# Final sum of a two-level mixture of experts: x1 and four of sixteen blocks summed by TensorE in PSUM

### What is the reference?

```python
def _moe_level(x, Wr, W1, b1, W2, b2, k):
    probs = jax.nn.softmax(jnp.einsum('bsd,de->bse', x, Wr), axis=-1)
    _, top_idx = jax.lax.top_k(probs, k)
    dispatch = jax.nn.one_hot(top_idx, probs.shape[-1], dtype=x.dtype).sum(axis=-2)
    xm = x[:, :, None, :] * dispatch[..., None]
    h = jax.nn.relu(jnp.einsum('bsed,edf->bsef', xm, W1) + b1)
    y = jnp.einsum('bsef,efd->bsed', h, W2) + b2
    return jnp.sum(y * probs[..., None], axis=2)

# x (2048, 256), adj (2048, 2048); levels of 4 and 8 experts, DFF 1024, top 2
x = x + gnn(layernorm(x), adj, W, b)                  # this sum is x1 in the kernel
h0 = _moe_level(layernorm(x), Wr0, W1_0, b1_0, W2_0, b2_0, 2)
x = x + _moe_level(h0, Wr1, W1_1, b1_1, W2_1, b2_1, 2)
```

### What does the change do?

Each of the eight PSUM banks now holds two blocks side by side, 512 columns of float32 (`bank_of`, `part_at`). TensorE first puts x1 into all eight banks, as eight products of the identity with two blocks of `x1_all`, and adds each block's correction on top, in the same accumulation. VectorE's step that added x1 goes away. Four blocks (3, 7, 8 and 12, `BY_PE`) leave VectorE: ScalarE makes diagonal matrices of their probabilities (`diag`, in the memory of `xr`), TensorE multiplies them by the two result rows and adds these in PSUM as well, and ScalarE copies the finished blocks out. VectorE takes the other twelve in two halves, and waits for a half's six corrections at once. The stores move from ScalarE's queue to SP's. TensorE's corrections no longer wait for VectorE to free a place.

```diff
--- before.py
+++ after.py
@@ -132,6 +132,7 @@
         cT_all = stage[:, 0, 0:NG * P]
         x1_all = R[:, EM * WSLOT:NSLOT * WSLOT].bitcast(F32).rearrange("p (j d) -> p j d", j=NB)
         p12 = sb("p12", [P, NB, 2])
+        diag = xr[:, :, :].rearrange("p b (r t) -> p (b r) t", t=P)
         stat = sb("stat", [P, 2, 6])
         mv = sb("mv", [P, 2, 2])
         rstd = sb("rstd", [P, 2])
@@ -266,6 +267,9 @@
         x1_back = sem("x1_back")
         corr_made = sem("corr_made")
         out_made = sem("out_made")
+        diags_made = sem("diags_made")
+        pe_blocks_made = sem("pe_blocks_made")
+        pe_blocks_kept = sem("pe_blocks_kept")
 
         x_loaded = [sem(f"x_loaded{h}") for h in range(2)]
         x_fetched = [sem(f"x_fetched{h}") for h in range(2)]
@@ -747,14 +751,26 @@
                     body(g, True, True)
             body(NG, False, True)
 
-        def corr_at(c):
-
-            i = c % (2 * GB)
-            if i < GB:
-                return Zq[:, i, 0:D]
-            if i < GB + 2:
-                return Y[:, i - GB, :]
-            return PM[:, 0:D] if i == GB + 2 else PX[:, 0:KD, :].rearrange("p k t -> p (k t)")
+        def bank_of(k):
+
+            return (PM, PX[:, :, :].rearrange("p k t -> p (k t)"), Zq[:, 0, :], Zq[:, 1, :],
+                    Zq[:, 2, :], Zq[:, 3, :], Y2[:, 0, :], Y2[:, 1, :])[k]
+
+        def bank_blocks(k):
+            c = k // GB * 2 * GB + k % GB
+            return c, c + GB
+
+        def part_at(c):
+            k = c // (2 * GB) * GB + c % GB
+            i = c // GB % 2
+            return bank_of(k)[:, i * D:(i + 1) * D]
+
+        BY_PE = (3, 7, 8, 12)
+
+        def upto(c):
+
+            by_pe = sum(i <= c for i in BY_PE)
+            return c + 1 - by_pe, by_pe
 
         def inside(r):
             return not isinstance(r, int) or 0 <= r < NB
@@ -894,6 +910,12 @@
                 sp.wait_ge(x1_stored[h], 8 * NB)
             sp.dma_start(x1_all, x1_dram.rearrange("(j p) d -> p j d", p=P)).then_inc(x1_back, 16)
             load_results(1)
+            for c in range(1, NB, 2):
+                made, kept = upto(c)
+                sp.wait_ge(out_made, made)
+                if kept:
+                    sp.wait_ge(pe_blocks_kept, kept)
+                sp.dma_start(out[(c - 1) * P:(c + 1) * P, :].rearrange("(j p) d -> p j d", p=P), out_all[:, c - 1:c + 1, :]).then_inc(out_stored, 16)
             sp.wait_ge(out_stored, 16 * NB // 2)
 
         @block.gpsimd
@@ -1121,6 +1143,11 @@
                 act.wait_ge(coef_transposed, l + 1)
                 act.wait_ge(w_lo, 2 * (sum(EXPERTS) if l else EXPERTS[0] + EARLY))
                 act.activation(cT_all, p_cT, ACT.Copy).then_inc(coef_kept, 1)
+                if l == 1:
+                    act.wait_ge(rows_lo, 2 * NB)
+                    for i, c in enumerate(BY_PE):
+                        for r in range(2):
+                            act.activation(diag[:, 2 * i + r, :], ident[:, :], ACT.Copy, scale=p12[:, c, r:r + 1]).then_inc(diags_made, 1)
                 for h in range(2):
                     act.wait_ge(y_sent[h], sent_all(l))
                 load_zero_results(act, l, range(1, GB, 2))
@@ -1131,9 +1158,9 @@
             pads(act, 1, range(1, EXPERTS[1], 2))
             tiles(1)
             results_done(1)
-            for c in range(0, NB, 2):
-                act.wait_ge(out_made, c + 2)
-                act.dma_start(out[c * P:(c + 2) * P, :].rearrange("(j p) d -> p j d", p=P), out_all[:, c:c + 2, :]).then_inc(out_stored, 16)
+            for i, c in enumerate(BY_PE):
+                act.wait_ge(pe_blocks_made, 2 * (i // 2) + 2)
+                act.activation(out_all[:, c, :], part_at(c), ACT.Copy).then_inc(pe_blocks_kept, 1)
 
         @block.vector
         def _(dve):
@@ -1351,19 +1378,16 @@
             tiles(1)
 
 
-            dve.wait_ge(x1_back, 16)
-            for g in range(NG):
-                blocks = range(g * GB, (g + 1) * GB)
-                dve.wait_ge(yab_loaded[g], 64)
-                for c in blocks:
-                    dve.wait_ge(corr_made, NB + c + 1)
-                    dve.scalar_tensor_tensor(out_all[:, c, :], yab[:, c, 1, :], p12[:, c, 1:2], corr_at(c), ALU.mult, ALU.add)
-                dve.drain()
-                dve.tensor_tensor(out_all[:, blocks[0]:blocks[0] + GB, :], out_all[:, blocks[0]:blocks[0] + GB, :],
-                                  x1_all[:, blocks[0]:blocks[0] + GB, :], ALU.add)
-                dve.drain()
-                for c in blocks:
-                    dve.scalar_tensor_tensor(out_all[:, c, :], yab[:, c, 0, :], p12[:, c, 0:1], out_all[:, c, :], ALU.mult, ALU.add).then_inc(out_made, 1)
+            for half_of in range(NG // 2):
+                dve.wait_ge(corr_made, NB + (NB - len(BY_PE)) // 2 * (half_of + 1))
+                for g in (2 * half_of, 2 * half_of + 1):
+                    dve.wait_ge(yab_loaded[g], 64)
+                    blocks = [c for c in range(g * GB, g * GB + GB) if c not in BY_PE]
+                    for c in blocks:
+                        dve.scalar_tensor_tensor(out_all[:, c, :], yab[:, c, 1, :], p12[:, c, 1:2], part_at(c), ALU.mult, ALU.add)
+                    dve.drain()
+                    for c in blocks:
+                        dve.scalar_tensor_tensor(out_all[:, c, :], yab[:, c, 0, :], p12[:, c, 0:1], out_all[:, c, :], ALU.mult, ALU.add).then_inc(out_made, 1)
 
         @block.tensor
         def _(pe):
@@ -1584,14 +1608,33 @@
             tiles(1)
             transpose_coefficients(1)
 
+            pe.wait_ge(x1_back, 16)
+            for k in range(2 * GB):
+                if k == 5:
+                    pe.wait_ge(coef_kept, 2)
+                if k == 6:
+                    pe.wait_ge(y_scaled, S * sum(TILES))
+                pe.matmul(bank_of(k), ident[:, :], x1_all.rearrange("p (h i b) d -> p h b i d", h=2, b=GB)[:, k // GB, k % GB], start=True, stop=False)
             pe.wait_ge(cb_loaded, 4 * GB * 16)
             pe.wait_ge(coef_kept, 2)
-            for c in range(NB):
-                g, b = c // GB, c % GB
-                if g >= 2:
-                    pe.wait_ge(out_made, (g - 1) * GB)
-                pe.matmul(corr_at(c), cT_all[CW * b:CW * (b + 1), g * P:(g + 1) * P], CB[CW * b:CW * (b + 1), :],
-                          start=True, stop=True).then_inc(corr_made, 1)
+            pe.wait_ge(diags_made, 2 * len(BY_PE))
+
+            def corrections(half_of, by_pe):
+                for k in range(GB * half_of, GB * half_of + GB):
+                    for c in bank_blocks(k):
+                        if (c in BY_PE) != by_pe:
+                            continue
+                        g, b = c // GB, c % GB
+                        if by_pe:
+                            pe.wait_ge(yab_loaded[g], 64)
+                            for r in range(2):
+                                pe.matmul(part_at(c), diag[:, 2 * BY_PE.index(c) + r, :], yab[:, c, r, :], start=False, stop=False)
+                        pe.matmul(part_at(c), cT_all[CW * b:CW * (b + 1), g * P:(g + 1) * P], CB[CW * b:CW * (b + 1), :],
+                                  start=False, stop=(c == bank_blocks(k)[1])).then_inc(pe_blocks_made if by_pe else corr_made, 1)
+
+            for by_pe in (False, True):
+                for half_of in range(2):
+                    corrections(half_of, by_pe)
 
 
 # ---- launch: one core; inputs and outputs as the reference has them ----
```

### What did one profiled run look like?

How to read it: one execution, slowest core, us unless ns; L and a number is a source line. 1 busy time by engine, 2 the same in 40 slices (tenths; PEclk the granted TensorE clock), 3 DMA queues, 4 the chain that set the end, 5 groups by cost and what they waited for, 6 DMA issues and landing times. The chain is left out here.

```text
span 808.5 us, 19709 instructions
## 1 busy us (share of the span) xinstructions
PE 654.1 (81%) x5550; PEld 547.8 (68%) x5551; DVE 479.8 (59%) x1327; ACT 415.8 (51%) x724; POOL 274.0 (34%) x431
## 2 busy tenths in 40 slices
PE   5667599889428899999999598158889999999941
PEld 3555498768317788888888354137678888888830
DVE  4788846566673777775554378726754444444418
ACT  6789613343416988885443032138855544555500
POOL 5566323456551132332222025702332222222220
PEclk9899899889659999999999668568999999999975
DMA  8776052463434465542220512444522222211436
GB/s 285 226 252 242 19 171 92 125 190 130 140 111 133 113 149 139 156 105 54 53 53 25 210 43 79 143 141 131 134 52 47 48 48 52 52 43 48 144 112 228
DMA packets 97802, 95.30 MB, mean 118 GB/s; under 512 B 59137, under 2 KB 83394, under 8 KB 95490
## 3 DMA queue, kind: packets, MB, share of 16 engines
q1 hardware_dynamic: 87922, 71.25, 31.4%
q0 software_dynamic: 7392, 20.23, 7.4%
q10 hardware_dynamic: 2416, 2.91, 1.2%
HBM read 58.66 MB, written 27.31 MB: 106 GB/s over the span
## 5 line engine op out<-in xcount | busy, mean ns | idle before, releaser
L1104 ACT ACTIVATE U<-Z,tprm 128x256 f32<-128x256 f32 (+1 forms) x352 | 167.9, 528 | 178.1 <-PE Z L1514 103.0
L1512 PE MATMUL Z<-xT,R 128*128 128x256 f16 (+1 forms) x704 | 182.8, 263 | 14.1 <-issue 9.2
L1514 PE MATMUL Z<-xT,R 128*128 128x256 f16 (+1 forms) x704 | 182.9, 263 | 0.0
L1513 PE MATMUL Z<-xT,R 128*128 128x256 f16 (+1 forms) x704 | 182.1, 262 | 0.0
L1296 DVE TENSOR_TENSOR rows<-U 128x512 f16<-128x512 f32 (+1 forms) x176 | 108.8, 618 | 111.9 <-ACT U L1110 108.9
L986 POOL DMA_INDIRECT ys<-yout,yid x76 | 73.9, 972 | 292.6 <-DVE yout L1270 266.1
L1526 PE MATMUL Y<-R,U 128*128 x608 | 167.3, 275 | 2.4 <-DVE yout L1270 2.3
L1527 PE MATMUL Y<-R,U 128*128 x608 | 167.2, 275 | 0.0
L1528 PE MATMUL Y<-R,rows 128*128 x608 | 167.0, 275 | 0.0
L1512 PEld LDWEIGHTS Z<-xT,R 128*128 x704 | 71.4, 101 | 30.1 <-issue 20.7
L1431 PE MATMUL Y<-U,R 128*128 128x256 f16 x256 | 74.1, 289 | 3.8 <-DVE U L1212 3.8
(11 more groups left out here) (258 smaller groups left out, 1054.7 us busy)
## 6 DMA issues: line engine op xcount, KB each, us to landing
stage<-in_L_ffn_W_dram SPq DMA_DIRECT2D x24, 1024.0 KB, 5.5
stage<-in_adj_dram SPq DMA_DIRECT2D x8, 1024.0 KB, 6.2
U<-in_adj_dram SPq DMA_DIRECT2D x8, 1024.0 KB, 5.4
R<-ys SPq DMA_DIRECT2D x16, 512.0 KB, 7.4
yout<-in_x_dram SPq DMA_DIRECT2D x18, 128.0 KB, 2.1
x_dram<-yout SPq DMA_DIRECT2D x16, 128.0 KB, 3.1
pad_rows<-zeros SPq DMA_DIRECT2D x8, 256.0 KB, 5.2
R<-x_dram SPq DMA_DIRECT2D x1, 2048.0 KB, 10.3
```

Source lines behind the costliest of these rows:

```text
L1104: act.activation(hid[:, c, 0:w], Z[:, c, 0:w], ACT.Relu, bias=tprm[:, h, 2 + c:3 + c], scale=tprm[:, h, 0:1]).then_inc(hid_made, 1)
L1512: pe.matmul(z, hi, xT[:, h, k, wide], start=(k == 0), stop=False)
L1513: pe.matmul(z, hi, xT[:, h, KD + k, wide], start=False, stop=False)
L1514: ins = pe.matmul(z, lo, xT[:, h, k, wide], start=False, stop=(k == KD - 1))
```

### How fast was the old version?

| what | before |
|---|---|
| time, median of 3 runs | 810.75 us (810.18 to 811.63) |
| profiled execution | 810.29 us, span 808.5 us |
| mean granted TensorE clock | 0.896 of full |
| busy: PE, DVE, ACT, POOL | 654.1, 479.8, 415.8, 274.0 us |
| VectorE's final sums | 787.36 to 805.90 us of the span |
| load of x1_all: issued, to landing | 748.4 us, 10.3 us |

### What was expected?

VectorE was taken as the bound, then the queues loading ys: last rows near 796, last group ending at 798.5 to 799.5, about 6.5 us earlier than 805.9. So 810.75 - 6.5 = 804.3 us, range 802.5 to 808.0.

### What happened to the run time?

New time over old: 0.9964, so close to no change.

The kernel is a little faster: 809.11 us median (806.85 to 812.74, 20 runs), against 812.02 us (807.75 to 814.03, 20 runs) for the kernel before, a ratio of 0.9964 with an interval of 0.9953 to 0.9975. That is 2.9 us (0.36%), where 6.5 us were forecast.

The account below looks back on a forecast made before the run.

Parts of the forecast that it names:

- VectorE bounds the sums: Where the change acts, VectorE sets the time: 4.55 us per group of four blocks before, about 2.5 us after.
- x1 costs 4 x 1.23 = 4.9 us there: On VectorE, the change takes away the four additions of x1, 4 x 1.23 = 4.9 us.
- x1 on TensorE fits into its idle gap at full clock: TensorE, idle from 777 to 783.7: eight x1 products, 6.8 us, fill this gap; first six corrections ready near 786.5.
- The fear that the clock would fall: TensorE's x1 products: clock 0.50 at once, x1 takes 13.7 us, kernel about 811.5 us; slower overall had chance 0.05.
- the load of the result rows becomes a second bound: Queues at a 0.96 share until about 797: the 4 MB of ys come no faster, last rows near 796.
- VectorE's last group ends 2.5 to 3.5 us behind the last of them: End of the sums: last rows of ys land near 796, the last group ends at 798.5 to 799.5.
- TensorE's and ScalarE's part of the last group would be done in the same time: After the last rows of ys: TensorE's and ScalarE's part also ends at 798.5 to 799.5.
- only the last store, 2.6 us, would follow the end of the sums: End of the kernel before: the last group's end, 805.90, is followed only by the last store, 2.6 us, to 808.5.

### Why the gain was half of what was forecast

The main cause: the two parts of the change pull against each other. Putting x1 into PSUM is worth 4.9 us by itself (measured alone, the time from the first issue of the load of the result rows to the end, here called the tail, fell from 26.2 to 21.3 us, and the kernel took 0.9943 of the time before). Giving four blocks to TensorE on top took 1.8 us of it back (23.1 us). They relieve VectorE, which is done 1.5 us earlier than with all sixteen blocks, but the last of them is finished by TensorE and ScalarE only 0.2 us before VectorE would have finished everything, and then four stores wait behind them.

- **That VectorE bounds the sums, and that x1 costs 4 x 1.23 = 4.9 us there: right.** The kernel with x1 alone shows this sum to a tenth.
- **That x1 on TensorE fits into its idle gap at full clock: right.** TensorE was busy for all 6.75 us from 779.95 to 786.70 at a granted clock of 1.00, the first corrections followed at 786.93, and VectorE had to wait for result rows, not for corrections. The fear that the clock would fall here did not come true. The Trainium skill ("TensorE: Matmul & The Clock Gate", Part 1: The HAM clock gate) gives this clock two states, 1.2 and 2.4 GHz, where only one or two cores of a die are busy. The trace agrees: corrections of 256 columns followed each other in 0.22 us at 1.00 and in 0.42 us at 0.50.
- **That the load of the result rows becomes a second bound, and VectorE's last group ends 2.5 to 3.5 us behind the last of them: right.** VectorE waited 1.04 us for the last rows. They came 14.5 us after the load's first issue, which on the clock of the page before is 796.8, 0.8 us later than estimated, and VectorE was done at 17.1 us (799.4 on that clock), 6.5 us earlier than before; this alone is the forecast gain.
- **That TensorE's and ScalarE's part of the last group would be done in the same time: wrong, mis-sized.** No time was worked out for it. Three of the four blocks ran at a clock of 0.50, at 3.2 us a block, and with the copies the part ended at 18.5 us, 1.3 us after VectorE. With the clock held at 1.00 by products of zeros in the waits, the last block took 1.75 us, the copies were done at 17.1 us, and the tail fell from 23.1 to 21.7 us.
- **That, as before, only the last store, 2.6 us, would follow the end of the sums: wrong, a term put at nothing.** It was 4.6 us. The stores stand in block order on one queue, as before, but now some of them wait for ScalarE's copies: the issuing engine waited for the copy of block 8, which itself waits for block 12, and the pairs that need no copy, (10,11) and (14,15), stood behind it. The queues were at a share of 0.02 from 801.3 to 804.5 us, then four stores of 256 KB went out together. With these pairs put ahead and released from that wait, the tail fell to 21.5 us, though TensorE was no faster. The Trainium skill ("DMA: Bandwidth & Descriptors", Anatomy of one DMA — SWDGE (gpsimd) path) says that a wait on a semaphore is made by the issuing sequencer before it dispatches, not by the DMA engines. The trace agrees, here for stores issued by SP: pair (10,11), ready at 798.92, was issued at 804.15, right behind the one it stood after.

The sum: 6.45 us of VectorE, less 1.33 us for TensorE and ScalarE, less 2.00 us for the stores, is 3.1 us, as the two traces show. The forecast in absolute time, 804.3 us, was further off (809.11) because the kernel before took 812.02 us over 20 runs instead of the 810.75 of the first three.

That the part ahead was slowed by the change is not what the runs show: the load of the result rows began anywhere from 782.7 to 786.7 us in the changed kernel and its six variants, which are nearly alike up to there, and in all seven the measured gain on the kernel before agrees with the shortening of the tail within 0.7 us. The two costs, of the clock and of the stores, were each taken away alone, not both in one kernel, so whether their gains add up is open. No run let ScalarE copy each block as soon as it is done, so what that pairing adds to the second cost is open too.

### What carries over to other kernels?

When work moves off the bounding engine, price it on the engine that receives it, at the clock granted in that stretch, up to the last store: here x1, which ran in an idle gap, was worth its full 4.9 us, while the four blocks, three of them at half clock and with stores waiting for their copies, cost 1.8 us. Four blocks whose rows arrive earlier cost still more, 3.6 us (tail 24.9 us), as they ran at half clock too and held seven stores instead of four. A queue that issues stores in a fixed order makes each wait for the slowest producer ahead of it, so a second producer needs its stores in the order in which they will be ready, each with its own wait.

### What was not expected of the hardware?

TensorE's clock stayed at 0.50 from 793 us to the end, though it was given work with hardly a pause: its instructions are recorded as busy for 7.93 of the 8.00 us from 794 to 802. What it did before it fell was the wait of 1.77 us up to 790.83; with products of zeros in that wait and the later ones (8, 5, 5 and 4 ahead of the four blocks) the clock was 1.00 to the end of TensorE's work, at 9.92 busy of 11.10 us.
